# Closing a patch by a small transpose, with normalising on GpSimd and a ring of three

**Trace summary.** How to read it: one execution, slowest core, us unless ns; L and a number is a source line. 1 busy time by engine, 2 the same in 40 slices (tenths; PEclk the granted TensorE clock), 3 DMA queues, 4 the chain that set the end, 5 groups by cost and what they waited for, 6 DMA issues and landing times. The chain is left out here.

```text
span 3685.8 us, 94081 instructions
## 1 busy us (share of the span) xinstructions
PE 3146.2 (85%) x35984; PEld 2551.0 (69%) x35984; DVE 2443.9 (66%) x4178; ACT 1651.0 (45%) x2901; POOL 1549.7 (42%) x730
## 2 busy tenths in 40 slices
PE   5999999999999999999757637886778788877877
PEld 4888888888888888888634426665666566656666
DVE  5777777777777777776577445666555556655665
ACT  2121121212112121121156447777777777777776
POOL 3656656566565656656500033332233223322331
PEclk9999999999999999999967759998999899999999
DMA  5011020200202012000198532224232323332222
GB/s 132 21 40 44 21 64 21 64 21 18 66 21 67 18 31 56 19 21 19 53 367 345 209 102 78 77 77 123 68 87 79 106 65 81 83 110 78 77 77 56
DMA packets 132093, 290.90 MB, mean 79 GB/s; under 512 B 28369, under 2 KB 64466, under 8 KB 130770
## 3 DMA queue, kind: packets, MB, share of 16 engines
q1 hardware_dynamic: 112338, 237.76, 22.5%
q10 hardware_dynamic: 18432, 33.56, 2.4%
q0 software_dynamic: 1152, 17.30, 1.1%
HBM read 202.82 MB, written 85.74 MB: 78 GB/s over the span
## 5 line engine op out<-in xcount | busy, mean ns | idle before, releaser
L469 DVE SCALAR_TENSOR_TENSOR prod<-filt,bf,xn 128x512 f32<-128x512 f32 x1024 | 760.5, 748 | 408.2 <-PE filt L531 403.4
L531 PE MATMUL filt<-x_hi,wf_hi 128*128 128x512 f32 x2304 | 903.4, 392 | 4.2 <-POOL x_lo L227 4.2
L531 PE MATMUL filt<-x_hi,wf_lo 128*128 128x512 f32 x2304 | 906.7, 394 | 0.0
L531 PE MATMUL filt<-x_lo,wf_hi 128*128 128x512 f32 x2304 | 900.1, 391 | 0.0
L293 ACT ACTIVATE fu_hi<-fused 128x512 fp32r<-128x512 f32 x128 | 81.0, 632 | 1210.1 <-DVE fused L409 1210.1
L1342 PE MATMUL tps<-ident,xnq 128*126 128x128 f32 x2816 | 437.9, 299 | 189.3 <-ACT xnq L1180 188.9
L1354 PE MATMUL aps<-r_hi,w2u 128*126 128x352 f32 x1536 | 451.4, 365 | 108.8 <-DVE r_lo L1263 63.9
L1195 ACT ACTIVATE cols<-aps,b2u,own 126x352 f32<-126x352 f32 x768 | 434.3, 663 | 219.6 <-DVE cols L1287 218.1
L1274 DVE SCALAR_TENSOR_TENSOR res<-cps,gsel,res 128x192 f32<-128x192 f32 x352 | 146.3, 416 | 564.8 <-PE cps L1367 557.0
L1342 PEld LDWEIGHTS tps<-ident,xnq 128*126 128x126 f32 x2816 | 326.4, 150 | 274.9 <-issue 146.1
L245 POOL TENSOR_TENSOR sums<-prod 128x1024 f32<-128x1024 f32 x128 | 308.1, 2407 | 468.9 <-DVE prod L469 468.9
(11 more groups left out here) (137 smaller groups left out, 3619.3 us busy)
## 6 DMA issues: line engine op xcount, KB each, us to landing
xn<-x SPq DMA_DIRECT2D x32, 1024.0 KB, 12.2
y<-ybuf ACTq DMA_DIRECT2D x128, 256.0 KB, 2.0
ys<-y SPq DMA_DIRECT2D x32, 1024.0 KB, 9.6
xs<-x SPq DMA_DIRECT2D x32, 1024.0 KB, 15.8
r<-rb POOLq DMA_DIRECT2D x8, 2112.0 KB, 11.5
r_lo<-r SPq DMA_DIRECT2D x64, 264.0 KB, 5.0
out<-res SPq DMA_DIRECT2D x128, 120.0 KB
xq<-x SPq DMA_DIRECT2D x64, 168.0 KB, 3.1
```

The costliest lines, as they stand in the source:

```text
L469: dve.scalar_tensor_tensor(prod[:, t, k, :].rearrange("p (h w) -> p h w", w=W), filt[:, (t * K0 + k) % RING, :].rearrange("p (h w) -> p h ...
L531: last = pe.matmul(dst, w(t), v(t), start=(n == 0), stop=(n == len(terms) - 1))
```

**Starting point.**

| what | before |
|---|---|
| median of three runs | 3697.92 us (3697.38 to 3700.18) |
| the profiled execution's own time | 3687.92 us |
| its span | 3685.8 us |
| TensorE matmul / weight load busy | 3146.2 / 2551.0 us |
| VectorE, ScalarE, GpSimd busy | 2443.9, 1651.0, 1549.7 us |
| granted TensorE clock, mean | 0.948 |

**Task.**

```python
# layer 1, x: (8, 256, 64, 64); K = 7, 16 groups of 16 channels
r  = relu(bn(einsum('bchw,oc->bohw', gn(x), w1) + b1))      # 128 channels
wm = einsum('bchw,oc->bohw', r, w2) + b2                    # 16 * 49 weights for each pixel
wm = wm.reshape(b, G, 1, K*K, h, w)
xu = unfold(gn(x), K).reshape(b, G, GC, K*K, h, w)
out = x + (wm * xu + eps).sum(axis=3).reshape(b, c, h, w)
```

**Change tried.**

- The wrap copies on ScalarE go. A second transpose of seven elements from the 64 partitions of the second group writes its result over the first seven partitions of that group's columns in the same PSUM tile.
- The second group's normalising goes from VectorE to GpSimd, and adding `y` to `x` goes from GpSimd to VectorE, as one instruction instead of two. VectorE does it at the end of a unit's first part.
- ScalarE normalises behind the last copy of a unit, no longer between the copies.
- The ring `xt` has three rows instead of six, so that two rows are transposed ahead of the products.

```diff
-        RING_T = 6
+        RING_T = 3
+        gate = sb("gate", [P, 1])
...
             def _(pool):
-                def add_y(u, h):
+                def normalise(u, h):
                     pool.wait_ge(norm_here, u + 1)
-                    pool.wait_ge(yq_in[h], u * (16 * QUARTERS) + 16 * QUARTERS)
-                    r0, r1 = HALVES[h]
-                    pool.tensor_tensor(yq[:, r0:r1, :], yq[:, r0:r1, :],
-                                       ynu[:, 0:1].rearrange("p (a b) -> p a b", a=1).to_broadcast([P, r1 - r0, W]),
-                                       ALU.mult).then_inc(y_scaled, 1)
-                    pool.wait_ge(y_scaled, 2 * u + (h + 1))
-                    pool.wait_ge(xq_in[h], u * (16 * QUARTERS) + 16 * QUARTERS)
-                    pool.tensor_tensor(xq[:, r0:r1, :], xq[:, r0:r1, :], yq[:, r0:r1, :], ALU.add).then_inc(x1_half, 1)
+                    pool.wait_ge(x1_half, 2 * u + (h + 1))
+                    positive(pool, t_ready, (u - 1) * TG + T_FREE[h])
+                    pool.tensor_tensor(gate[64:P, :], gate[64:P, :], gate[64:P, :], ALU.mult)
+                    for n, to, of in patch_pieces(1, h):
+                        last = pool.tensor_scalar(to, of, abu[64:P, n, 0:1], abu[64:P, n, 1:2], ALU.mult, ALU.add)
+                    last.then_inc(xn_pool, 1)
...
+                def begin(u, h):
+                    pool.wait_ge(xn_pool, 2 * u + (h + 1))
...
                 with pool.Fori(1, UNITS) as u:
                     for h in range(2):
-                        add_y(u, h)
-                    begin(0, u)
+                        normalise(u, h)
+                        begin(u, h)
...
             def _(act):
-                def wrap(u, c):
-                    if c == 0 or BR * (c - 1) + PR <= SPLIT < BR * c + PR:
-                        act.wait_ge(xn_dve, 2 * u + (1 if c == 0 else 2))
-                    at = PC * BR * c
-                    act.activation(xnq[64:P, :, at:at + K1], xnq[64:P, :, at + PATCH:at + PATCH + K1],
-                                   ACT.Identity).then_inc(wrapped, 1)
...
-                    wrap(u, 0)
                     for n in range(TG):
...
-                        if half == 1 and c + 1 < HB:
-                            wrap(u, c + 1)
...
-                        if after and T_FREE[0] <= n + 1 < T_FREE[0] + 4:
-                            normalise(u + 1, 0, n + 1 - T_FREE[0])
...
                     if after:
-                        for piece in range(4):
-                            normalise(u + 1, 1, piece)
+                        for h in range(2):
+                            normalise(u + 1, h)
...
             def _(dve):
+                def add_y(u, h):
+                    dve.wait_ge(xq_in[h], u * (16 * QUARTERS) + 16 * QUARTERS)
+                    dve.wait_ge(yq_in[h], u * (16 * QUARTERS) + 16 * QUARTERS)
+                    dve.wait_ge(norm_here, u + 1)
+                    r0, r1 = HALVES[h]
+                    v = xq[:, r0:r1, :]
+                    dve.scalar_tensor_tensor(v, yq[:, r0:r1, :], ynu[:, 0:1], v, op0=ALU.mult,
+                                             op1=ALU.add).then_inc(x1_half, 1)
...
+                    if after:
+                        for h in range(2):
+                            add_y(u + 1, h)
                     k = 0
                     for c in range(HB):
                         add_products(u, c)
-                        if after and c in (2, 3):
-                            for piece in (2 * c - 4, 2 * c - 3):
-                                normalise(u + 1, 0, piece)
-                        if after and c in (7, 8):
-                            for piece in (2 * c - 14, 2 * c - 13):
-                                normalise(u + 1, 1, piece)
...
             def transposes(u, c):
-                    pe.wait_ge(wrapped, u * HB + (c + 1))
...
                         for m in range(4):
                             last = pe.transpose(tps[0:PATCH, n % 2, P * m:P * m + P],
                                                 xnq[:, 4 * half + m, PC * BR * c:PC * BR * c + PATCH], ident[:, :])
+                            end = PC * BR * c + PATCH
+                            last = pe.transpose(tps[0:K1, n % 2, P * m + 64:P * m + P],
+                                                xnq[64:P, 4 * half + m, end:end + K1], ident[64:P, 64:P])
                         last.then_inc(t_ready, 1)
```

More of the change, by code:

```diff
@@ L973, in layer1_involution @@
         a_ready, a_dve, a_act = sem("a_ready"), sem("a_dve"), sem("a_act")
-        norm_here, xn_act, xn_dve, res_begun = sem("norm_here"), sem("xn_act"), sem("xn_dve"), sem("res_begun")
-        wrapped, y_scaled = sem("wrapped"), sem("y_scaled")
+        norm_here, xn_act, xn_pool, res_begun = sem("norm_here"), sem("xn_act"), sem("xn_pool"), sem("res_begun")
         t_ready, t_copied = sem("t_ready"), sem("t_copied")
@@ L1038, in load_x @@
                     positive(sp, xn_act, 2 * (u - 1) + (h + 1))
-                    positive(sp, xn_dve, 2 * (u - 1) + (h + 1))
+                    positive(sp, xn_pool, 2 * (u - 1) + (h + 1))
                     positive(sp, res_begun, 2 * (u - 1) + (h + 1))
@@ L1110, in _ @@
                 load_r(0, 0)
-                sp.wait_ge(pads, 2)
+                sp.wait_ge(pads, 4)
                 for h in range(2):
@@ new lines, in normalise @@
+                    positive(pool, t_ready, (u - 1) * TG + T_FREE[h])
[5 more added lines that the diff above has]
+                    pool.wait_ge(xn_pool, 2 * u + (h + 1))
+                    positive(pool, stored[h], u * (16 * QUARTERS))
+                    r0, r1 = ((0, BR * C_SPLIT), (BR * C_SPLIT, HROWS))[h]
+                    pool.tensor_tensor(res[:, r0:r1, :], xq[:, HALO + r0:HALO + r1, :],
+                                       ynu[:, 1:2].rearrange("p (a b) -> p a b", a=1).to_broadcast([P, r1 - r0, W]),
+                                       ALU.add).then_inc(res_begun, 1)
+                    pool.wait_ge(res_begun, 2 * u + (h + 1))
@@ L1148, in _ @@
+                pool.memset(gate[:, :], 0.0).then_inc(pads, 1)
                 pool.memset(xq[:, :, :], 0.0).then_inc(pads, 1)
@@ L1150, in _, with normalise @@
                 pool.memset(xnq[:, :, :], 0.0).then_inc(pads, 1)
-                pool.wait_ge(pads, 3)
+                pool.wait_ge(pads, 4)
                 for h in range(2):
-                    add_y(0, h)
-                begin(0, 0)
+                    normalise(0, h)
+                    begin(0, h)
                 with pool.Fori(1, UNITS) as u:
                     for h in range(2):
-                        add_y(u, h)
-                    begin(0, u)
+                        normalise(u, h)
+                        begin(u, h)
             @block.scalar
             def _(act):
[L1162 to L1173, removed]
-                def wrap(u, c):
-                    if c == 0 or BR * (c - 1) + PR <= SPLIT < BR * c + PR:
-                        act.wait_ge(xn_dve, 2 * u + (1 if c == 0 else 2))
-                    at = PC * BR * c
-                    act.activation(xnq[64:P, :, at:at + K1], xnq[64:P, :, at + PATCH:at + PATCH + K1],
-                                   ACT.Identity).then_inc(wrapped, 1)
+                def normalise(u, h):
+                    act.wait_ge(norm_here, u + 1)
+                    act.wait_ge(x1_half, 2 * u + (h + 1))
+                    positive(act, t_ready, (u - 1) * TG + T_FREE[h])
+                    for n, to, of in patch_pieces(0, h):
+                        last = act.activation(to, of, ACT.Identity, bias=abu[0:64, n, 1:2], scale=abu[0:64, n, 0:1])
+                    last.then_inc(xn_act, 1)
                 def split(t, k):
@@ L1223, in _ @@
                 act.wait_ge(const_in, 64)
-                act.wait_ge(pads, 3)
+                act.wait_ge(pads, 4)
                 for h in range(2):
-                    for piece in range(4):
-                        normalise(0, h, piece)
+                    normalise(0, h)
                 for k in range(AHEAD):
@@ L1238, in norm @@
                     positive(dve, xn_act, 2 * u)
-                    positive(dve, xn_dve, 2 * u)
+                    positive(dve, xn_pool, 2 * u)
                     dve.tensor_tensor(abu[:, :, :], ab[:, t, p, :].rearrange("p (o n) -> p o n", o=1).to_broadcast([P, 3, 2]),
@@ L1310, in _ @@
                 dve.wait_ge(const_in, 64)
-                dve.wait_ge(pads, 3)
+                dve.wait_ge(pads, 4)
                 dve.memset(msk[:, :, :], 1.0).then_inc(masked, 1)
@@ L1320, in _ @@
                 for h in range(2):
-                    for piece in range(4):
-                        normalise(0, h, piece)
+                    add_y(0, h)
                 for k in range(AHEAD):
@@ L1333, in transposes @@
                         pe.wait_ge(xn_act, 2 * u + (1 if c == 0 else 2))
-                        pe.wait_ge(xn_dve, 2 * u + (1 if c == 0 else 2))
```

(2 more changed lines are left out.)

**After the run.** Run time went up by 30.8%.

The kernel became slower: 4837.99 us against 3699.03 us, medians of four runs each, a ratio of 1.308 (95% interval 1.3057 to 1.3103). The first part of the program is unchanged: the first tap of the involution starts at 2148.27 us, and at 2148.53 before. The loss lies in the involution.

The account below looks back on a forecast made before the run. TensorE, busy without much waiting once a unit's transposes begin, was to set the pace: 40.1 us plus 6.2 for small transposes gives 46.3 a unit, 1.7 more, 54 us in 32 units, some 10 given back; 3740 us, range 3640 to 3815.

Parts of the forecast that it names:

- The rest of the sum: Per unit in the kernel's second half, without the 88 small transposes: 16.2 + 11 x 2.04 + 0.5 + 0.94 = 40.1 us.
- the 2.04 of my sum: TensorE's time for one of a unit's eleven rows: eight transposes 1.09 us, products 0.95.
- The delay behind ScalarE's normalising: Eight pieces (6.2 us a unit) behind ScalarE's last copy: column writes start 4.0 us in, end at 17.6, not 15.0.
- 10 us for changes of images: Units that change images and the start may give back some 10 us, as ScalarE's splits find more room.
- the price of a small transpose: 88 a unit on TensorE, each between 0.03 and 0.137 us, taken as 0.07: 6.2 us a unit.
- The second failed step: Products of a row on TensorE were taken as 0.95 us; the prediction mentions no granted clock.
- My strongest way to the other side: Small transposes cost only 0.03 us, a unit 42.7 us, the kernel about 3640 us; chance of faster 0.30.

**Why the prediction was wrong.**

The main cause of the measured 1139 us is the order of the transposes. Each small one, over 64 partitions, stands between two large ones over 128, so TensorE changes between the two heights sixteen times in a row of blocks. Each change costs about 0.12 us at full clock, and so many of them together come with a granted clock of 0.50 for most of every unit. With the same transposes ordered four large, then four small, the kernel takes 3724.08 us, 1114 less.

- **The rest of the sum held only in part.** The change had other parts: VectorE's and ScalarE's work moved, the wrap copies gone, a shorter ring. For a unit without the small transposes I had 40.1 us. With them left out one unit of the trace takes 39.8 us, but the 24 units away from a change of images take 38.9 on the mean, mainly because a row takes 1.87 us and not the 2.04 of my sum. I had added the durations of merged lines, which overlap. The delay behind ScalarE's normalising was right: column writes begin 4.04 us after the first tap (3035.20 to 3039.24) without the small transposes, and I had 4.0; in the change itself they begin 3.36 us after it (3013.38 to 3016.74). In all, these parts gained 210 us (3485.16 against 3695.38, ratio 0.9426), where 4.5 us a unit and 10 us for changes of images come to 154: the first unit and the six beside a change of images alone gained about 70 us.
- **The failed step is the price of a small transpose.** I took 0.07 us, bounded by 0.03 (a product call) and 0.137 (a large transpose). The rows behind these bounds all show an operation among its like. None shows an operation over 64 partitions between two over 128, so 0.137 was no upper bound. The pair took 0.41 us at full clock, 0.27 above a large one, and 0.61 after the clock fell. When the same small transposes stand four together, they cost 0.085 us each, all told ((3724.08 - 3485.16) / 32 / 88), near my 0.07, and the kernel takes 3724.08 us, close to the 3740 that I forecast for the change. That nearness is partly luck: 0.085 still holds two changes of height for every four, and the gain elsewhere was larger than forecast. Nor did the range follow from the bounds: 0.137 us for each of the 88 makes a unit of 52.2 us and a kernel of about 3930, and the range ended at 3815.
- **The second failed step, unspoken, is the clock.** The sum kept a row's products at 0.95 us. They took 1.51, at a grant of 0.50. The rows that I summed from ran at a grant near 1 before the change, and I asked nothing of what the change would do to it. The Trainium skill, page "TensorE: Matmul & The Clock Gate", section "Part 1: The HAM clock gate (the "warmup" mystery)", says that the grant has two levels, and follows how busy the engine is; the two levels agree with 1.00 and 0.50 here. But the records of this kernel are without a gap while it falls, and their ends are modelled, so the busy share of a profile did not foretell it.
- **My strongest way to the other side** was a cheap small transpose. The unexpected came from the side that I had forecast, beyond the range: 4838 us where it ended at 3815. That the sign came out is no credit to the sum, which had the kernel some 40 us slower at full clock.

The bill, with the clock's part as what remains: -210 us for all but the small transposes; +239 us for these in groups of four; +517 to 548 us for the twelve further switches in a row of blocks at full clock (an estimate: ordered two by two, with four further switches, the kernel took 3896.52 us, which is 172 us more, or 183 against the kernel before of each session; three times that is taken); and the remaining 562 to 593 us go with the fallen clock, which no run took away alone. The trace gives the same order of size: some 2390 pairs (by their share of those counted) 0.20 us longer and 352 rows of products 0.58 us longer, from start to start, come to about 670 us. Long times of the small transposes themselves are ruled out by the regrouping, rewritten PSUM columns by writing them to other banks (still 0.41 and 0.61 us a pair, 4943.15 us), and the number of operations by a second transpose over all 128 partitions, which streams twice the columns of the small one in the same order, and with which the kernel takes 3751.86 us. How the clock's grant depends on the switches between eight and sixteen in a row of blocks stays open.

**What to carry to other kernels.**

A small TensorE operation on fewer partitions was priced here by its neighbours: count the changes of height in the order as written, and group operations of one height, or take the small one over all partitions. Here neither made the change worth while: grouped by four it took 3724.08 us and over all partitions 3751.86, against 3695.38 before. Price an operation from starts, and from rows in which it stands beside the neighbours that it will have. When a sum rests on TensorE being the engine that never waits, take its durations at both clock levels, because a kernel whose matmul records lie without a gap can still be granted half its clock.

**What was not expected of the hardware.**

- A change between 128 and 64 partitions costs about 0.12 us at full clock, linear over two, four and eight of them in a half row of four large and four small transposes (0.91, 1.15, 1.64 us).
- Height is not all that can matter. The first product, over 126 partitions with 32 weight columns, follows the last transpose after 0.20 us instead of 0.11, in the kernel before as well (median of 224 such borders in its trace). Which property of the products brings this about no run shows. A change from taps with 352 columns to transposes with 128 shows no such delay (0.17 us, then 0.11 each), and neither does one from 126 to 7 weight columns (0.11).
- With eight changes in a row of blocks the grant was 1.00 in the rows (2.30 us of transposes, 0.9 of products); with sixteen it fell to 0.50 and stayed there until the next taps (0.64 over their first 2.3 us, then 1.00), with TensorE shown as 94% busy over the kernel.
- Taken over all 128 partitions, a transpose with 7 weight columns follows a large one after 0.11 us, less than the 0.137 that eight large ones in 1.09 us suggested; the merged duration contains the last one's whole record of 0.27 us.
